# Tokens of x transposed in one pass without centring; means taken off later by ScalarE's bias and VectorE's subtractions

### What does this kernel compute?

```python
def _ln_c(v, eps=1e-06):
    m = jnp.mean(v, axis=1, keepdims=True)
    s = jnp.var(v, axis=1, keepdims=True)
    return (v - m) / jnp.sqrt(s + eps)

x = x + _L0_conv_ref(_ln_c(x), ...)   # depthwise 3x3 convs, offsets, gather of values, attention, 1x1 conv
t = _to_tokens(x)
t = t + _L0_ffn_ref(_ln_t(t), ...)    # 4 experts of 384 hidden units, the 2 best weighted, exact gelu
```

### What does the change do?

The product with the centring matrix becomes a plain transpose, so the tokens in `xT` keep their mean. The statistics now give the mean as well. ScalarE's part becomes one Identity activation a tile, with scale `rstd` and bias `-mean * rstd`, which VectorE works out into `su` in one more small instruction ahead of the signal `x_stats`. VectorE's part becomes four subtractions of the mean and then the four multiplications as before. For batch 1, whose statistics lie in a buffer apart, two more small tiles are set aside. The plans of the order are unchanged.

```diff
--- before.py
+++ after.py
@@ -285,8 +285,8 @@
         mean_of = hid[0:C, 0, 0:C]
         warm = hid[:, 2, 0:WARM]
         stats_of = Stats(st, sa, sd, sv, si, su, mean, rstd)
-        early = [hid[:, 1, NT * (6 + n):NT * (7 + n)] for n in range(5)]
-        early_stats = Stats(hid[:, 1, 0:6 * NT].rearrange("p (t k) -> p t k", k=6), None, early[0], early[1], early[2].bitcast(i32), early[3], None, early[4])
+        early = [hid[:, 1, NT * (6 + n):NT * (7 + n)] for n in range(7)]
+        early_stats = Stats(hid[:, 1, 0:6 * NT].rearrange("p (t k) -> p t k", k=6), early[5], early[0], early[1], early[2].bitcast(i32), early[3], early[6], early[4])
 
         def x_stats_of(b):
 
@@ -530,10 +530,8 @@
 
                 for s in slots:
                     before(s)
-                    if s == 0:
-                        pe.wait_ge(centred, 1)
-                        if not first(b):
-                            pe.wait_ge(x_in[b], 16)
+                    if s == 0 and not first(b):
+                        pe.wait_ge(x_in[b], 16)
                     if first(b):
                         for n, (start, end) in enumerate(X_PARTS):
                             if s == start:
@@ -541,7 +539,7 @@
                     bank = act_bank(b, "xT", s)
                     for j in range(QUARTERS):
                         t0 = (j * QT + s) * TP
-                        last = nc.tensor.matmul(bank[0:TP, j * C:(j + 1) * C], x_of(b)[:, t0:t0 + TP], ident_gate[:, 0:C], start=True, stop=True)
+                        last = nc.tensor.transpose(bank[0:TP, j * C:(j + 1) * C], x_of(b)[:, t0:t0 + TP], ident[0:C, 0:C])
                     last.then_inc(act_full, 1)
 
             def halo(bank, at, pieces, rows):
@@ -872,6 +870,12 @@
                     last = nc.scalar.activation(tile, tile, ACT.Copy, scale=m.rstd[0:TP, n:n + 1])
                 return last
 
+            def centre_and_scale(m, tiles):
+
+                for n, tile in tiles:
+                    last = nc.scalar.activation(tile, tile, ACT.Identity, bias=m.su[0:TP, n:n + 1], scale=m.rstd[0:TP, n:n + 1])
+                return last
+
             def x_to_tokens(b, before=lambda g: None, slots=range(QT)):
                 for s in slots:
                     before(s)
@@ -885,7 +889,7 @@
                 for n, s in enumerate(reversed(range(TOP_TILES + 1, QT))):
                     before(n)
                     act.wait_ge(x_stats, b + 1)
-                    scale(x_stats_of(b), [(s * QUARTERS + j, tiles_of(s)[:, :, j, :]) for j in range(QUARTERS)]).then_inc(x_normed_act, 1)
+                    centre_and_scale(x_stats_of(b), [(s * QUARTERS + j, tiles_of(s)[:, :, j, :]) for j in range(QUARTERS)]).then_inc(x_normed_act, 1)
 
             def padded(b, before=lambda g: None):
                 for g in range(2 * BLOCKS):
@@ -1141,23 +1145,35 @@
                 statistics(m, TP, NT, eps, False, turn).then_inc(stats, 1)
                 dve.wait_ge(stats, b + 1)
 
+            def centred_tokens(m, b, last, turn):
+
+                link(last)
+                link(statistics(m, TP, NT, LN1_EPS, True, turn))
+                v.scalar_tensor_tensor(m.su[0:TP, :], m.mean[0:TP, :], -1.0, m.rstd[0:TP, :], ALU.mult, ALU.mult).then_inc(x_stats, 1)
+
             def bn_x(b, g):
                 return bn(x_stats_of(b), b, g, lambda n: tiles_of(n // QUARTERS)[:, :, n % QUARTERS, :], "xT")
 
             def scale_x(b):
-                by = x_stats_of(b).rstd[0:TP, :].rearrange("p (s o j u) -> p s o j u", j=QUARTERS, o=1, u=1)
+                less, by = (m[0:TP, :].rearrange("p (s o j u) -> p s o j u", j=QUARTERS, o=1, u=1) for m in (x_stats_of(b).mean, x_stats_of(b).rstd))
                 for s in range(TOP_TILES + 1):
                     part = tiles_of(s)
+                    lessened[s] = step(v.tensor_tensor(part, part, less[:, s, :, :, :].to_broadcast([TP, BLOCKS, QUARTERS, CB]), ALU.subtract))
+                for s in range(TOP_TILES + 1):
+                    part = tiles_of(s)
+                    need(lessened[s])
                     ins = v.tensor_tensor(part, part, by[:, s, :, :, :].to_broadcast([TP, BLOCKS, QUARTERS, CB]), ALU.mult)
                     if s >= TOP_TILES - 1:
                         ins.then_inc(x_normed, 1)
 
+            lessened = {}
+
             def norm_x(b, turn):
 
                 for g in range(NG):
                     last = bn_x(b, g)
                     turn()
-                norm_tokens(x_stats_of(b), b, last, LN1_EPS, x_stats, turn)
+                centred_tokens(x_stats_of(b), b, last, turn)
                 scale_x(b)
                 turn()
 
@@ -1292,7 +1308,7 @@
                         for g in range(2 * m, min(2 * m + 2, NG)):
                             last_x = bn_x(b + 1, g)
                     if m == 4:
-                        norm_tokens(x_stats_of(b + 1), b + 1, last_x, LN1_EPS, x_stats, no_turn)
+                        centred_tokens(x_stats_of(b + 1), b + 1, last_x, no_turn)
                     if m == 5:
                         scale_x(b + 1)
                     if m >= 3:
```

### What did one profiled run look like?

How to read it: one execution, slowest core, us unless ns; L and a number is a source line. 1 busy time by engine, 2 the same in 40 slices (tenths; PEclk the granted TensorE clock), 3 DMA queues, 4 the chain that set the end, 5 groups by cost and what they waited for, 6 DMA issues and landing times.

```text
span 728.0 us, 10664 instructions
## 1 busy us (share of the span) xinstructions
PE 695.9 (96%) x3709; PEld 493.2 (68%) x3709; DVE 571.9 (79%) x1503; ACT 386.4 (53%) x726; POOL 210.4 (29%) x185
## 2 busy tenths in 40 slices
PE   9889998999999999999999999999998998999995
PEld 8666667666776665656767665666654665888884
DVE  7987478999999677899997686999953375677774
ACT  2441218444555428545546257445432166999995
POOL 3006300021158201111185101121473122344443
PEclk9998999999999999999999999999998999999999
DMA  9053100245554411554644413346545110111111
GB/s 205 11 150 85 33 1 1 69 79 103 131 152 105 98 20 19 108 139 89 178 108 107 70 27 66 81 91 145 133 102 104 21 49 35 52 60 57 59 50 36
DMA packets 29956, 58.79 MB, mean 81 GB/s; under 512 B 6384, under 2 KB 20432, under 8 KB 29616
## 3 DMA queue, kind: packets, MB, share of 16 engines
q0 software_dynamic: 11584, 17.90, 16.0%
q1 hardware_dynamic: 14336, 32.64, 15.1%
q10 hardware_dynamic: 3984, 7.57, 3.3%
HBM read 30.37 MB, written 14.65 MB: 62 GB/s over the span
## 4 chain that ended last, share of the span: by engine, by line
PE 79%; ACT 6%; DVE 5%; DMA 4%; POOL 3%; issue 2%; SPq 0%; POOLq 0%; ACTq 0%
PE py L785 21%; PE pd L698 8%; PE ph L801 6%; PE ph L803 5%; PE ph L802 5%; PE ph L593 3%; PE pa L544 3%; PE pa L686 3%; PE ph L821 2%; PE ph L823 2%; PE ph L822 2%; PE py L833 2%; PE py L836 2%; PE py L834 2%; POOL big L1522 2%
## 5 line engine op out<-in xcount | busy, mean ns | idle before, releaser
L785 PE MATMUL py<-hid,w 128*96 128x448 f32 x504 | 234.8, 547 | 13.0 <-ACT hid L1056 8.6
L1056 ACT ACTIVATE hid<-ph,b 128x448 f32<-128x448 f32 x252 | 158.8, 632 | 146.0 <-PE ph L803 142.6
L801 PE MATMUL ph<-x_hi,w_hi 96*128 96x448 f32 x252 | 164.7, 654 | 0.0
L1533 POOL DMA_DIRECT2D xbuf<-ye x76 | 64.4, 847 | 324.8 <-DMA xbuf<-ye 162.8
L1522 POOL DMA_INDIRECT big<-value_table,rows x64 | 85.6, 1338 | 75.5 <-DVE rows L1246 42.8
L785 PEld LDWEIGHTS py<-hid,w 128*96 128x96 f32 x504 | 81.8, 165 | 31.8 <-ACT hid L1056 14.0
L803 PE MATMUL ph<-x_hi,w_lo 96*128 96x448 f32 x252 | 93.1, 369 | 0.0
L802 PE MATMUL ph<-x_lo,w_hi 96*128 96x448 f32 x252 | 92.3, 366 | 0.0
L1469 DVE SCALAR_TENSOR_TENSOR ye<-py,b,gate_all 96x448 f32<-96x448 f32 x112 | 75.2, 674 | 11.7 <-PE py L785 8.1
L1535 POOL TENSOR_TENSOR xbuf<-xbuf,ye 96x448 f32<-96x448 f32 x36 | 54.2, 1505 | 102.2 <-DVE ye L1469 99.5
L1496 DVE TENSOR_TENSOR hid_lo<-hid,hid_hi 128x448 fp32r<-128x448 f32 x84 | 59.4, 708 | 27.9 <-ACT hid L1065 27.5
(11 more groups left out here) (177 smaller groups left out, 1078.4 us busy)
## 6 DMA issues: line engine op xcount, KB each, us to landing
gate_all<-gate_rows SPq DMA_DIRECT2D x56, 336.0 KB, 3.4
xbuf<-ye POOLq DMA_DIRECT2D x76, 168.0 KB, 3.5
value_table<-valT ACTq DMA_DIRECT2D x6, 1176.0 KB, 7.9
out<-xbuf SPq DMA_DIRECT2D x28, 168.0 KB, 2.0
xbuf<-in_x SPq DMA_DIRECT2D x3, 1176.0 KB, 10.9
value_table<-valT SPq DMA_DIRECT2D x2, 672.0 KB, 5.6
big<-value_table,rows POOLq DMA_INDIRECT x64, 3.0
value_table<-valT SPq DMA_DIRECT2D x2, 504.0 KB, 6.9
```

The costliest lines, as they stand in the source:

```text
L785: nc.tensor.matmul(py[e % 2][0:C, 0:GPIX], w2[:, c, :], hid[:, k % 3, :], start=(j == 0), stop=(j == CPE - 1)).then_inc(hid_used, 1)
L801: nc.tensor.matmul(bank, w1_hi[:, cols], xh(b, g), start=True, stop=False)
L1056: nc.scalar.activation(hid[:, k % 3, :], ph[k % 2][:, 0:GPIX], ACT.Gelu, bias=b1[:, k % NCH:k % NCH + 1]).then_inc(hid_act, 1)
L1533: pool.dma_start(to, ye[0:C, e, :], accum_op=ALU.add).then_inc(ye_summed, 16)
```

### What were the times without the change?

| | |
|---|---|
| time, median of 3 runs | 731.45 us (727.64 to 736.46) |
| profiled execution, its own time | 729.86 us |
| its span | 728.0 us |
| TensorE (PE) busy | 695.9 us, 96% |
| VectorE (DVE) busy | 571.9 us, 79% |
| ScalarE (ACT) busy | 386.4 us, 53% |
| GpSimd (POOL) busy | 210.4 us, 29% |
| chain that ended last | PE 79%, ACT 6%, DVE 5%, DMA 4%, POOL 3%, issue 2% |
| mean granted TensorE clock | 0.984 |

### What was expected?

TensorE was taken to bound the kernel nearly throughout, with VectorE as full where the change acts. -2.3 + 1.5 + 1.2 + 1.2 + 2.4, less some 1.5 us slack, gave +2.5 us on 731.45: 734 us, range 724 to 742.

### What happened to the run time?

Change in run time: +1.1%.

The kernel after takes 736.74 us in the median (732.71 to 742.93) beside 729.37 us (724.96 to 736.77) for the kernel before in the same series: a ratio of 1.0112, 95% interval 1.0085 to 1.0138. It is slower by about 8 us. The two profiled executions differ by nearly as much in span, 735.4 against 728.0 us.

The account below looks back on a forecast made before the run.

Parts of the forecast that it names:

- the likeliest class: Whole kernel: time within 1% of before, chance 0.67; faster by over 1% 0.12, slower by over 1% 0.21.
- The head: Batch 0's norm lies on the path: about 1.2 us more, where ScalarE's slightly slower part ran beside it.
- batch 0's statistics: Head: batch 0 gains nothing from the transposes, as VectorE's slow first instructions hold up its statistics.
- TensorE's gain: Tokens by plain transposes: 0.44 us a slot, 3.1 us in each of batches 2 and 3, about 2.3 us in batch 1.
- The engine that eats it: Batch 2's norm: VectorE's slot 2 multiplication ends near 236.6 us, TensorE comes 3.1 us earlier, so its gain becomes a wait.
- The net for batch 2: Batch 2's stage ends 1.5 us later than before, TensorE's gain having become a wait for VectorE.
- Batch 1's norm: After 107.71 us, where VectorE was already behind TensorE: 2.4 us more on the path.
- Batch 3: Looks the same as batch 2, TensorE's gain becoming a wait for VectorE: 1.2 us later.
- The 1.5 us of slack: Slack in gathers and waits behind the summed points, taken off the sum: some 1.5 us.

### Why the direction was right and the size was not

The forecast was 734 us, 2.5 us slower, with the likeliest class within 1%; measured were 8 us and 1.12%.

The measured 736.74 us lies between the forecast's 724 and 742 us, but TensorE's clock, which brought most of the loss, stood nowhere in its sum.

**The main cause is TensorE's clock.** Averaged over the timed executions, the stretches at 1.2 GHz cost 12.6 us in the kernel before and 20.1 us in the kernel after (span times one less the mean granted clock, which counts idle time too). That is 7.4 us of a difference of 8.0 us between the mean times; what is left of the two times differs by 0.6 us. This account is somewhat too large: among the executions of one kernel, 1 us more of this loss goes with 0.8 us more time (28 of the kernel after) or 0.9 us (35 of the kernel before), so an estimate of the clock's part is 6 to 6.5 of the 8 us, and waits are the rest. With the change in batch 0 alone the kernel took 4.5 us more than before, most of it clock loss (16.4 against 12.6 us); with the change in batches 1 to 3 alone it took 4.7 us more, and about half of that was clock loss (15.1 us).

In the head, the transposes back of batch 0 wait for VectorE's multiplication of slot 2, which now stands behind four subtractions and comes 1.1 us later, while TensorE itself, with shorter transposes ahead, is done 1.7 us sooner. It idles 4.1 us instead of 1.3, and from 22 to 33 us its granted clock is 0.54 instead of 1.00, so the values of batch 0 are done 4.4 us later. With ten more idle products in the head of the changed kernel the granted clock behind them stayed at full and the kernel took 733.55 us, by the ratios some 3.5 us less than without them. With the change in batch 0 alone, eight more idle products took off 3.4 us as well. Each gain alone is about the size of its uncertainty (3.3 and 4.3 us); together they are clear of it. The Trainium skill, "TensorE: Matmul & The Clock Gate", section "HAM oscillation — how this bites in real kernels", describes waits between short bursts of products after which the array runs at half clock again; the trace agrees in the head, with its 4.1 us of idle time.

**The head was forecast at +1.2 us and cost +4.4.** The step left out was the clock: it counted only how much later slot 2 would be (21.93 against 20.84 us, which was right) and took TensorE's speed behind it as given; the other 3.3 us are the half clock's. That batch 0's statistics would gain nothing was nearly right: they were ready 0.7 us earlier than before (the bias at 18.6 us, against 19.3 us for `rstd`), and ScalarE's longer activations took that and more, ending at 23.11 instead of 22.65 us.

**TensorE's gain was sized right and did not last.** Per slot the transposes saved about 0.4 us; the trace has 2.1 us for batch 1 (forecast 2.3) and 2.9 us for batch 2 (forecast 3.1). That the gain turns into waits was right too. With the two-pass product put back and all else kept, the kernel took 738.97 us, no more than could be told from the changed kernel's 736.74, so the transposes bring nothing here that can be measured.

**The engine that eats it was partly wrong.** The forecast had TensorE wait some four microseconds for VectorE's subtractions at batch 2's norm. That wait was 0.24 us. Of the 2.9 us gained, 2.5 had gone before the norm began, in waits for the experts' outputs that VectorE writes at fixed places between convolutions; VectorE was busy for 26.6 of the 27 us from 205 to 232 us before the change and for 26.9 after it. At the norm TensorE waited for a gelu that ScalarE held back, with the statistics arriving later and its 12 activations taking 459 ns instead of 361 each (which of the two counts more, no run shows). With the subtractions left out in batches 1 to 3 TensorE waited for that gelu just as long (1.00 against 0.97 us), and batch 2 still lost 1.2 us, so the subtractions are not what it pays for. The Trainium skill, "ScalarE: Activation LUTs", section "What ACT_TABLE_LOAD costs", puts about 93 ns on each operand of one value per partition; the trace has 98 ns for the bias. The net for batch 2, forecast at +1.5 us, was +1.0 us in the trace.

**Batch 1's norm** was forecast at +2.4 us and took +1.9 us, in the kernel with the change in all batches and in that with the change in batches 1 to 3 alone. The forecast put it down to VectorE alone. TensorE does wait there for additions that stand behind the subtractions (1.85 us), but with the subtractions left out 1.1 of the 1.8 us between two fixed points of this stage stayed: ScalarE's 12 activations took 4.39 us instead of 3.28, and a copy that TensorE needs stands behind them. So, by the order of the traces, the longer activations are the larger part of what this norm costs, a term that the forecast left out here.

**Batch 3** was forecast at +1.2 us. From ahead of its tokens to behind its norm the profiled execution fell 5.4 us further behind, and the kernel with the change in batches 1 to 3 alone 4.2 us: TensorE waited 2.9 and 2.0 us for the gelu and was granted half its clock behind the wait. In the changed kernel with more idle products in the head it also waited 2.0 us, the clock stayed full, and the stage cost +1.2 us, as forecast; without the subtractions, and with the two-pass product put back, it cost 1.1 and 1.2 us, also at full clock. Whether this wait costs the clock thus differs between executions.

**The 1.5 us of slack** that the sum took off behind these points did not appear: the 4.2 us by which the first experts started late in the profiled execution were still 4.3 us at the 42nd hidden chunk of the experts.

What stays open is what exactly lets the clock fall. With the change in batch 0 alone and 28 idle products TensorE idled only 1.33 us, much like the kernel before (1.29 us), and the granted clock was still 0.69 from 22 to 33 us in the profiled execution, while the times were those of before within their uncertainty (ratio 0.997 to 1.006).

### What carries over to other kernels?

Ahead of work that TensorE starts after a wait, ask what the wait does to its clock, not only how long it is: a wait of 4.1 us where there had been 1.3 made the work behind it 4.4 us late, 1.1 us by its later start and 3.3 us by half speed. If a change moves work from TensorE to engines that feed it, compare the arrival of both at every point where TensorE waits in order; where the feeding engine is already full, as VectorE was, the time saved on TensorE is only more waiting. When idle filler products stand ahead of a wait, size them anew whenever the work before them gets shorter or the data behind them comes later.

### What did the runs show of the hardware?

- Eight one-pass transposes of 96x112 tiles took 0.82 us where eight two-pass products of the same tiles took 1.72 us in the timeline before.
- A second operand with one value per partition made ScalarE's activation of 112x96 98 ns longer in the groups' mean (459 against 361 ns).
- VectorE's additions over 112x28 took 1.44 and 2.15 us in the head, beside GpSimd's products, and 0.2 us each elsewhere, so batch 0's statistics ended little earlier though the tokens came sooner. The timeline of the kernel after shows them together:

```profile
11.71 1.44 DVE L1115 TENSOR_TENSOR sa<-st 112x28 f32<-112x28 f32 x1
13.04 2.11 POOL L1559 TENSOR_TENSOR ye<-ident,conv_w 128x1152 f32<-128x1152 f32 x1
13.07 2.15 DVE L1116 TENSOR_TENSOR sd<-st 112x28 f32<-112x28 f32 x1
15.14 0.20 DVE L1117 TENSOR_TENSOR sv<-st 112x28 f32<-112x28 f32 x1
```
- The mean granted clock differs between executions of one kernel (0.964 to 0.989 in 35 of the kernel before). From 12 to 16 us, in the middle of the idle products, it was 0.68 in the changed kernel with ten more of them and 0.81 with the change in batch 0 alone, and 1.00 in the kernel before and the kernel after.
- A wait of 2.0 us of TensorE ahead of batch 3's norm was followed by half clock in one kernel (with the change in batches 1 to 3 alone, 0.50 from 392 to 396 us) and by full clock in another (with ten more idle products, 1.00).
